# A transformer block with four experts: the experts' first layer in pieces of 128 rows, the weights' split moved ahead of the normalisation

**Profiler page.** The page is one execution under the profiler, slowest core; times in us unless marked ns, Lnnn a source line. Parts: engine busy times, 40 slices in busy tenths (PEclk is TensorE's granted clock), DMA queues, the critical chain, the costliest instruction groups (busy, mean ns, idle before and its releaser), DMA issues. The chain is left out here.

```text
span 1443.3 us, 26739 instructions
## 1 busy us (share of the span) xinstructions
PE 1308.1 (91%) x8140; PEld 1211.8 (84%) x8140; DVE 1146.8 (79%) x1802; ACT 597.1 (41%) x1668; POOL 914.5 (63%) x799
## 2 busy tenths in 40 slices
PE   5899999999899899899999998088999999999996
PEld 4688888888788788788888887088999999999995
DVE  0899999999999899899989997165666666666662
ACT  1444444444444344444444443043444444444442
POOL 1466677777777688777767877435555556555552
PEclk9999999999999999999999998589999999999998
DMA  6202112022020202202020000525455445445540
GB/s 234 78 1 78 52 44 89 12 92 73 27 88 12 89 11 88 89 12 88 14 89 12 11 12 17 156 77 132 121 153 149 126 142 156 137 124 153 151 121 19
DMA packets 77283, 120.12 MB, mean 83 GB/s; under 512 B 13838, under 2 KB 50490, under 8 KB 77200
## 3 DMA queue, kind: packets, MB, share of 16 engines
q1 hardware_dynamic: 67312, 99.72, 23.0%
q0 software_dynamic: 9888, 19.54, 3.8%
HBM read 97.58 MB, written 22.62 MB: 83 GB/s over the span
## 5 line engine op out<-in xcount | busy, mean ns | idle before, releaser
L729 POOL TENSOR_TENSOR at_av_prod<-at_weight,at_qv 128x2304 f32<-128x2304 f32 x98 | 404.0, 4122 | 33.2 <-POOL at_weight L723 28.8
L440 PE MATMUL at_p_y<-at_av_prod,ident 128*128 128x144 f32 x2352 | 314.3, 292 | 0.0
L440 PEld LDWEIGHTS at_p_y<-at_av_prod,ident 128*128 128x128 f32 x2352 | 302.3, 195 | 0.1
L546 DVE TENSOR_TENSOR at_qk_prod<-at_qv,at_p_k 128x2304 f32<-128x2304 f32 x98 | 249.6, 2547 | 18.0 <-issue 14.6
L596 DVE TENSOR_REDUCE at_score<-at_qk_prod 128x288 f32<-128x2304 f32 x98 | 248.9, 2540 | 0.0
L1010 PE MATMUL experts_p_he<-experts_xn_part,experts_w_part 96*128 96x384 f32 x1296 | 239.1, 341 | 3.1 <-DVE experts_xn_part L949 3.1
L1022 PE MATMUL experts_p_oe<-w,experts_hT 128*128 128x192 f32 x1296 | 227.0, 330 | 13.4 <-DVE experts_y_out L961 12.9
L1010 PEld LDWEIGHTS experts_p_he<-experts_xn_part,experts_w_part 96*128 96x128 f32 x1296 | 228.6, 190 | 3.5 <-issue 3.5
L1022 PEld LDWEIGHTS experts_p_oe<-w,experts_hT 128*128 128x128 f32 x1296 | 210.5, 191 | 23.1 <-DVE experts_y_out L961 23.1
L403 PE MATMUL at_p_h<-WT,x_sb 128*128 128x196 f32 x1176 | 216.4, 334 | 2.1 <-DVE at_h_sb L560 1.4
L981 ACT ACTIVATE experts_hT<-experts_p_he,b 128x384 f32<-128x384 f32 x216 | 125.5, 581 | 218.2 <-PE experts_p_he L1010 218.2
(11 more groups left out here) (125 smaller groups left out, 1736.2 us busy)
## 6 DMA issues: line engine op xcount, KB each, us to landing
w<-w SPq DMA_DIRECT2D x72, 576.0 KB, 4.4
x_sb<-xT SPq DMA_DIRECT2D x84, 448.0 KB, 6.1
experts_x_in<-rows SPq DMA_DIRECT2D x36, 295.5 KB, 3.2
b<-b SPq DMA_DIRECT2D x36, 96.0 KB, 3.8
rows<-at_pad SPq DMA_DIRECT2D x7, 295.5 KB, 4.5
out<-experts_y_out,experts_token POOLq DMA_INDIRECT x108, 3.9
rows<-at_rows,at_slot POOLq DMA_INDIRECT x98, 2.6
w_nat<-tok_W SPq DMA_DIRECT2D x1, 576.0 KB, 4.7
```

The costliest lines, as they stand in the source:

```text
L440: mm = nc.tensor.matmul(p_y[:, 0:PE_HEADS * DV], c["ident"][:], av_prod[t.two][:, 0:PE_HEADS, k, :], start=k == 0, stop=k == HEADS - 1)
L546: nc.vector.tensor_tensor(qk_prod[:].rearrange("p (h k f) -> p h k f", h=HEADS, k=HEADS), q.broadcast_to([128, HEADS, HEADS, DV]), k.broad ...
L729: nc.gpsimd.tensor_tensor(av_prod[t.two][:], weight[:].unsqueeze(3).broadcast_to([128, HEADS, HEADS, DV]), v.rearrange("p (k d) -> p k d", ...
```

**Timings so far.**

| what | value |
|---|---|
| median of three runs | 1447.45 us |
| profiled execution, its own time | 1445.31 us |
| profiled execution, its span | 1443.3 us |
| busy over the span: PE, VectorE, ScalarE, POOL | 91%, 79%, 41%, 63% |
| busy from 1200 to 1300 us (100 us): PE, VectorE, ScalarE, POOL | 98.16, 64.02, 41.72, 57.12 us |
| granted TensorE clock in that stretch; share of the DMA engines | 1.00; 0.47 |

**Reference program.**

```python
xn = layernorm(h)                                    # h: (12544, 192) float32
expert = argmax(softmax(xn @ gate_w + gate_b - gate_center))
hid = gelu(einsum('tc,ech->eth', xn, w1) + b1)       # w1: (4, 192, 768)
out_all = einsum('eth,ehc->etc', hid, w2) + b2       # w2: (4, 768, 192)
h = h + take(out_all, expert)                        # exact gelu; float32 out
```

**Change tried.** The 192 features go in a piece of 128 and one of 64. The 64 are loaded, scaled and transposed twice, so that they fill 128 partitions: the lower 64 hold their high part and the upper 64 their low part. W1's last 64 rows are loaded twice likewise. The two products high by high and high by low of that piece become one matmul, and low by high one that adds low by low too: five matmuls in place of six. W1 comes in three transfers that count up a semaphore of their own, the rows in two; W2 and the biases have a second semaphore, for which only POOL (`h1b2`), ScalarE (b1) and the second layer wait. On VectorE the split of W1 now stands between the variance and the scaling of the rows. The output's additions stay behind the split of the rows.

```diff
-HIGH_LOW = ((0, 0), (0, 1), (1, 0))
+KB = D - 128
+UP_JOBS = ((0, 0, 0), (1, 0, 0), (0, 0, 1), (0, 1, 0), (1, 1, 0))
...
 def load_w1(sp, c, a, u, expert):
-    sp.dma_start(c["w1"][u][:], a["w1"][bass.ds(expert, 1)].rearrange("o (k p) f -> p (o k) f", k=ND))\
-        .then_inc(c["w_loaded"][u], 16)
+    rows = a["w1"][bass.ds(expert, 1)].rearrange("o c f -> (o c) f")
+    for dst, src in ((c["w1"][u][:, 0, :], rows[0:128, :]), (c["w1"][u][0:KB, 1, :], rows[128:D, :]),
+                     (c["w1"][u][KB:128, 1, :], rows[128:D, :])):
+        sp.dma_start(dst, src).then_inc(c["w1_loaded"][u], 16)
...
-        x_in = [sb(f"x_in{u}", [128, SLOTS, ROW]) for u in range(2)]
+        x_in = [sb(f"x_in{u}", [128, SLOTS, KB + ROW]) for u in range(2)]
...
-                    sp.dma_start(x_in[u][:], dram["rows"][bass.ds(row, TILE), :].rearrange("(p i) d -> p i d", p=128))\
-                        .then_inc(x_loaded[u], 16)
+                    row = dram["rows"][bass.ds(row, TILE), :].rearrange("(p i) d -> p i d", p=128)
+                    sp.dma_start(x_in[u][:, :, 0:D], row[:, :, 0:D]).then_inc(x_loaded[u], 16)
+                    sp.dma_start(x_in[u][:, :, D:KB + ROW], row[:, :, 128:ROW]).then_inc(x_loaded[u], 16)
...
-                    pool.wait_ge(w_loaded[u], round_of(j, u, WL))
+                    pool.wait_ge(w2_loaded[u], round_of(j, u, WL))
...
                         nc.vector.bn_aggr(mv[:, i, :], stats[:, i, :]).then_inc(mv_done, 1)
+
+                def normal_rest(j, u):
                     dve.wait_ge(rstd_done, j + 1)
                     for i in range(SLOTS):
-                        nc.vector.tensor_scalar(xn[u][:, i, :], x_in[u][:, i, 0:D], mv[:, i, 0:1], rstd[:, i:i + 1],
+                        nc.vector.tensor_scalar(xn[u][:, i, :], x_in[u][:, i, 0:D + KB], mv[:, i, 0:1], rstd[:, i:i + 1],
                                                 ALU.subtract, ALU.mult).then_inc(xn_done, 1)
...
-                def split(j, u):
-                    wait(dve, w_loaded[u], round_of(j, u, WL))
+                def split_w(j, u):
+                    wait(dve, w1_loaded[u], round_of(j, u, WL))
...
+                def split_x(j, u):
...
-                    for k in range(ND):
-                        dve.wait_ge(x_masked, ND * j + k + 1)
-                        nc.vector.tensor_tensor(xn_part[u][1][:, k, :], p_t[k][:, 0:TILE], x_upper[:, k, :],
-                                                ALU.subtract).then_inc(x_low, 1)
+                    dve.wait_ge(x_masked, 2 * j + 1)
+                    nc.vector.tensor_tensor(xn_part[u][1][:, 0, :], p_t[0][:, 0:TILE], x_upper[:, 0, :],
+                                            ALU.subtract).then_inc(x_low, 1)
+                    dve.wait_ge(x_masked, 2 * j + 2)
+                    nc.vector.tensor_tensor(xn_part[u][0][KB:128, 1, :], p_t[1][KB:128, 0:TILE], x_upper[KB:128, 1, :],
+                                            ALU.subtract).then_inc(x_low, 1)
...
                         normal(j + 1, 1 - u)
-                        split(j + 1, 1 - u)
+                        split_w(j + 1, 1 - u)
+                        normal_rest(j + 1, 1 - u)
+                        split_x(j + 1, 1 - u)
...
-                    nc.scalar.copy(xn_part[u][0][:], x_upper[:]).then_inc(x_high, 1)
+                    nc.scalar.copy(xn_part[u][0][:, 0, :], x_upper[:, 0, :]).then_inc(x_high, 1)
+                    nc.scalar.copy(xn_part[u][0][0:KB, 1, :], x_upper[0:KB, 1, :]).then_inc(x_high, 1)
...
-                        jobs = [(k, wp, xp) for k in range(ND) for wp, xp in HIGH_LOW]
-                        for n, (k, wp, xp) in enumerate(jobs):
+                        for n, (wp, k, xp) in enumerate(UP_JOBS):
                             mm = nc.tensor.matmul(p_h[(KH * u + m) % 4][:, 0:TILE],
                                                   w1_part[u][wp][:, k, m * 128:(m + 1) * 128], xn_part[u][xp][:, k, :],
...
                     if later(j):
                         transposes(j + 1, 1 - u)
+                    pe.wait_ge(w2_loaded[u], round_of(j, u, WL))
```

More of the change, by code:

```diff
@@ L798, in load_w2 @@
                      (c["b2"][u][:], a["b2"][one].rearrange("o d -> (o d)").partition_broadcast(128))):
-        sp.dma_start(dst, src).then_inc(c["w_loaded"][u], 16)
+        sp.dma_start(dst, src).then_inc(c["w2_loaded"][u], 16)
 def experts(nc, sem, c, a, dram, out, passed):
@@ L810, in ps @@
             return ctx.enter_context(nc.psum_tensor("experts_" + name, [p, 512], F32))
-        x_in = [sb(f"x_in{u}", [128, SLOTS, ROW]) for u in range(2)]
-        w1, w2, b1, b2, w_loaded = c["w1"], c["w2"], c["b1"], c["b2"], c["w_loaded"]
+        x_in = [sb(f"x_in{u}", [128, SLOTS, KB + ROW]) for u in range(2)]
+        w1, w2, b1, b2 = c["w1"], c["w2"], c["b1"], c["b2"]
+        w1_loaded, w2_loaded = c["w1_loaded"], c["w2_loaded"]
         h1b2 = [sb(f"h1b2_{u}", [128, SLOTS, D]) for u in range(2)]
@@ L820, in experts @@
         neg_half = sb("neg_half_e", [128, 1])
[L821 to L826, removed]
+        xn = [sb(f"xn_e{u}", [128, SLOTS, D + KB]) for u in range(2)]
+        xn_part = [[sb(f"xn_part{part}_{u}", [128, 2 - part, TILE], F32R) for part in range(2)] for u in range(2)]
+        w1_part = [[sb(f"w1_part{part}_{u}", [128, 2, HID], F32R) for part in range(2)] for u in range(2)]
+        x_upper = sb("x_upper", [128, 2, TILE])
+        w1_upper = sb("w1_upper", [128, 2, HID])
         hT = sb("hT", [128, KH, TILE])
         y_out = [sb(f"y_out{u}", [128, SLOTS, D]) for u in range(2)]
-        p_t = [ps(f"p_te{k}", KD) for k in range(ND)]
+        p_t = [ps(f"p_te{k}") for k in range(2)]
         p_h = [ps(f"p_he{i}") for i in range(4)]
@@ L839, in experts @@
          x_masked, x_high, x_low, w_masked, w_high, w_low, up_done, gelu_done, down_done, y_done, h1b2_done, token_done, half_set) = (sem("e_" + n) for n in names)
-        XL, WL = 16, 16 * 4
+        XL, WL = 16 * 2, 16 * 3
         def loop(engine, step):
@@ L900, in normal @@
                                             ALU.add).then_inc(h1b2_done, 1)
-                    nc.gpsimd.tensor_copy(token[u][:], x_in[u][:, :, DG]).then_inc(token_done, 1)
+                    nc.gpsimd.tensor_copy(token[u][:], x_in[u][:, :, KB + DG]).then_inc(token_done, 1)
                 def step(j, u):
@@ L941, in split @@
                     nc.vector.tensor_tensor(w1_part[u][1][:], w1[u][:], w1_upper[:], ALU.subtract).then_inc(w_low, 1)
-                    wait(dve, x_high, j)
+                def split_x(j, u):
+                    wait(dve, x_high, 2 * j)
                     for k in range(ND):
@@ L964, in _ @@
                 normal(0, 0)
-                split(0, 0)
+                split_w(0, 0)
+                normal_rest(0, 0)
+                split_x(0, 0)
                 loop(dve, step)
@@ L979, in step @@
                         if m == 0:
-                            act.wait_ge(w_loaded[u], round_of(j, u, WL))
+                            act.wait_ge(w2_loaded[u], round_of(j, u, WL))
                         nc.scalar.activation(hT[:, m, :], p_h[(KH * u + m) % 4][:, 0:TILE], ACT.Gelu,
@@ L995, in transposes @@
                         for i in range(SLOTS):
-                            mm = nc.tensor.transpose(p_t[k][:, i * 128:(i + 1) * 128], xn[u][:, i, k * KD:(k + 1) * KD],
+                            mm = nc.tensor.transpose(p_t[k][:, i * 128:(i + 1) * 128], xn[u][:, i, k * 128:(k + 1) * 128],
                                                      c["ident"][:])
@@ L1000, in step @@
                 def step(j, u):
-                    pe.wait_ge(w_loaded[u], round_of(j, u, WL))
                     pe.wait_ge(w_low, j + 1)
                     pe.wait_ge(w_high, j + 1)
-                    pe.wait_ge(x_high, j + 1)
+                    pe.wait_ge(x_high, 2 * (j + 1))
                     pe.wait_ge(x_low, ND * (j + 1))
@@ L1007, in step @@
                         wait(pe, gelu_done, KH * j + m - 3)
-                        jobs = [(k, wp, xp) for k in range(ND) for wp, xp in HIGH_LOW]
-                        for n, (k, wp, xp) in enumerate(jobs):
+                        for n, (wp, k, xp) in enumerate(UP_JOBS):
                             mm = nc.tensor.matmul(p_h[(KH * u + m) % 4][:, 0:TILE],
                                                   w1_part[u][wp][:, k, m * 128:(m + 1) * 128], xn_part[u][xp][:, k, :],
-                                                  start=n == 0, stop=n == len(jobs) - 1)
+                                                  start=n == 0, stop=n == len(UP_JOBS) - 1)
                         mm.then_inc(up_done, 1)
@@ L1057, in build @@
             "fill_i": sb("fill_i", [1, E], I32),
-            "w1": [sb(f"w1_{u}", [KD, ND, HID]) for u in range(2)],
+            "w1": [sb(f"w1_{u}", [128, 2, HID]) for u in range(2)],
             "w2": [sb(f"w2_{u}", [128, KH, D]) for u in range(2)],
@@ L1062, in build @@
             "b2": [sb(f"b2_{u}", [128, D]) for u in range(2)],
```

(3 more changed lines are left out.)

**Forecast.** TensorE, nearly always busy at 13.33 us a tile, would now wait over 2 us for the scaled rows, making 14.7 us a tile. 35 x 1.35 = 47 us more gave 1492 us, between 1446 and 1506.

**Outcome.** Change in run time: +3.7%.

| | before | after |
|---|---|---|
| median of four runs | 1446.58 us | 1500.9 us (1497.0 to 1501.67) |
| ratio | 1 | 1.0366, 95% interval 1.0330 to 1.0402 |
| span of the profiled execution | 1443.3 us | 1498.4 us |
| PE, VectorE, POOL busy over the span | 91%, 79%, 63% | 86%, 78%, 61% |
| mean of a tile in the experts' stage (36 starts of the first layer) | 13.53 us | 15.10 us |

The change made the kernel 54 us slower. All of it lies in the experts' stage: from the first to the last start of the first layer pass 473.7 us before and 528.5 us after.

What follows compares the result with a forecast made beforehand.

Steps and rivals of the forecast that it cites:

- The first layer ends about 5.5 us after its start: First layer on TensorE: dropping six of 36 matmuls a tile, at 0.18 us each, saves 1.1 us.
- The two engines shut each other out; 1/std is ready at 5.7 us: Normalisation beside W1's split: 1/std, asked for at about 2.6 us, waits for VectorE's subtraction to end near 4.8 us.
- POOL's addition may hold up the scaling; it ends near 7.9 us: Scaling on VectorE: POOL may start adding first and stretch three scalings to 1.97 us from the usual 0.96.
- Transposes and second layer follow in about 6.8 us: 14.7 us a tile: TensorE after the scaling: about 6.8 us more, wider transposes included, against 6.75 us from transposes to next tile before.
- 35 x 1.35 = 47 us more: Experts' stage in sum: each of 35 tiles grows by 1.35 us, making the kernel 47 us slower.
- The strongest way to the other side: 1425 us: POOL's power undisturbed beside the split, subtraction 1.75 us, scaling ends at 5.8, tile 12.7 us; faster by over 0.5%: 0.20.

**Why the prediction was right, and which terms were off.**

The prediction was 1492 us, in a range from 1446 to 1506; the kernel took 1500.9 us, against 1446.58 before. The waits that it named were all there. Its sum had two sizes wrong and left out one term, TensorE's clock, and that these errors largely cancelled is luck.

**The main cause.** VectorE splits W1 before it scales the rows, and in that order VectorE and POOL twice shut each other out on the chain that TensorE waits for: the split holds up POOL's 1/std, and POOL's addition of residual and bias then holds up the scaling. TensorE waited 2.5 us a tile for the scaled rows. Of the 55 us between the two traces, 30 are these waits net of what the change saves, and 25 are TensorE's clock, which fell after such waits in 15 of 36 tiles. With the rows scaled first again, and all else of the change kept, the kernel took 1424.0 us beside 1444.1 before.

**"The first layer ends about 5.5 us after its start."** Right: 5.51 us for 30 matmuls. The saving of 1.1 us was worth nothing, because the transposes that follow had to wait: with a sixth matmul put back, which computes nothing new, a tile took 14.44 us, as without it.

**"The two engines shut each other out; 1/std is ready at 5.7 us."** Right: 5.8 us. Either POOL's addition of epsilon took 1.73 us in place of 0.26 and ended 0.09 us behind VectorE's subtraction (the low part of W1), or the power took 2.27 in place of 0.89 and ended 0.74 us behind it. With both small operations taken from POOL (and its addition made to wait) the kernel took 1423.1 us, against 1440.4 with them. The prediction had this from one row of before, a cast of three elements that took 1.71 us and ended with the subtraction; in the stage's first tile the same subtraction, with POOL at rest, took 1.75 us and not 2.78. The Trainium skill, in "SBUF — State Buffer", section "Who interferes with whom", says of VectorE and POOL that an instruction holding the pair of ports they share keeps it to its end and the other engine "fully blocks"; it counts a VectorE instruction with two SBUF inputs among those that contend with a POOL instruction that reads SBUF. The traces agree: what was held up ended behind the other engine's end by its own usual length less some 0.16 us (epsilon by 0.09 of 0.26 us, the power by 0.74 of 0.89, and the subtraction, with the rows scaled first, by 1.61 of 1.76 us behind POOL's addition). That is waiting for the other's end, and not both running slower.

**"POOL's addition may hold up the scaling; it ends near 7.9 us."** Right: 7.9 us, with three scalings in 2.09 us. With POOL's addition made to wait for the scaled rows they took 1.06 us and the kernel 1440.4 us. That step was read from the first tiles of the kernel before, where the two met by chance.

**"Transposes and second layer follow in about 6.8 us: 14.7 us a tile."** Mis-sized by 0.3 us: they took 6.5 us, and a tile whose clock held 14.4. Before, they took 6.75 us, 0.3 of it a wait that vanished; the wider transposes took 0.87 us for 0.82 and explain little of the rest.

**"35 x 1.35 = 47 us more."** The sum lacked a term and counted four tiles wrongly. It carried TensorE's wait at its own length and put the clock at nothing, without a reason; the clock cost 25 us. Two other errors hid most of that. A steady tile whose clock held grew by 1.13 us (14.44 for 13.31) and not by 1.35, which is 8 us too much over 35 tiles. And the first four tiles, which the sum took for steady ones, got 4.7 us shorter with the clock's share set aside (59.19 us, 2.9 of them clock, for 60.96), mainly because the split no longer waited 4.16 us in the fourth of them for the bias b2; that is another 9 us. So 31 x 1.13 - 4.7 = 30 us, and 25 us of clock, make the 55 us between the two traces. What shows the clock's share is the kernel with a useless sixth matmul: TensorE waited 1.5 us in place of 2.5, the granted clock from 1000 to 1400 us was 1.00 in place of 0.95, and it took 1475.1 us, 26 us less with more work. The kernel before already had such a row: in its fourth tile TensorE waited 3.92 us, and the 12 matmuls behind the wait took 3.78 us at a granted clock of 0.54, in place of 2.22 us. The Trainium skill, in "TensorE: Matmul & The Clock Gate", section "What's actually happening", says that the clock is set by how busy the engine has lately been; that fits the granted clock of 0.55 in the 3.8 us that began 0.7 us behind a wait of 2.5 us. What decides in which tiles it falls, after waits of equal length, stays open.

**"The strongest way to the other side: 1425 us."** It needs POOL's power to run undisturbed beside the split, and no run has that. With the two small operations moved to VectorE and POOL's addition made to wait, the kernel took 1423.1 us, but not in the way that was described: the scaling ended at 6.5 us and not 5.8, a tile took 12.97 us and not 12.7, and 9 us came from the first four tiles.

**What to carry to other kernels.**

An engine's small operations can become as long as the other engine's large one if the two share access to SBUF, the memory that both read: before moving a large VectorE operation, ask what POOL does in that stretch and who waits for it. A row that is longer in some tiles than in others, and ends with another engine's row, can show the lock before the change is made. Count a new wait of TensorE not only at its length: what it does to the granted clock can cost nearly as much, and an order in which work saved ends in a wait can be slower than the one with the work. Look at the first tiles apart from the steady ones: a wait that stands in one of them alone can be worth as much as a small gain in all.

**What was not expected of the hardware.**

POOL's issue of a scatter and VectorE's mask hold each other up too, and which of them is longer went with which started when. Where the mask started 0.30 us after the third scatter, the scatter took 1.38 us and the mask 0.96; where it started 0.53 us after it, the scatter took 0.97 us and the mask 1.22. The chip gave TensorE a lower clock after waits of 2.3 to 2.7 us between stretches of full work, in 15 tiles of 36, and kept the clock after waits of 2.3 to 2.6 us in others. After the shorter waits before the transposes (0.2 to 1.6 us) in three kernels of 36 tiles each, the second layer never ran slower.
